# Output projection ahead of the q/k projection on TensorE, and bank copies ahead of exponentials and turned probs on ScalarE

## The diff under test

On TensorE `project_out` goes ahead of `project_qk` in each slot. On ScalarE `other_work` (the copies out of the general banks) stands right behind the penalties in all slots; the exponentials and `copy_turned` follow, with `copy_turned` first in odd slots and last in even ones. The high part of ctx is taken in slot 5 instead of 6, the dense layer's turned input is copied last in slot 5. On GpSimd `low_c` goes ahead of `less_penalty` in slot 6.

```diff
@@ TensorE, body
                 for p in range(PAIRS):
+                    if has_unit(it, p - 5):
+                        project_out(it, p, 5)
                     if p < 6 and has_unit(it, p + 2):
                         project_qk(it, p)
                     if p == 7 and has_unit(it, 8):
                         project_qk(it, 6)
-                    if has_unit(it, p - 5):
-                        project_out(it, p, 5)
                     if p % 2 == 0 and has_unit(it, p - 4):
                         times_v(it, p, 4)
@@ ScalarE, other_work
                 if has_batch(it, -2):
-                    if p == 5:
-                        empty(it, ("ft",), copy_to(rounded_t[:].rearrange("p t c k -> p (t c k)")), dt=BF16)
                     if p == 6:
                         empty_ffn(it, 0)
                         empty_ffn(it, 1)
@@ ScalarE, body
                     if p == 5 and has_batch(it, 1):
                         high_part(xt_hi, xt, x_high)
-                    if p == 6 and has_batch(it, 1):
-                        high_part(ct_hi, ct, c_high)
...
                     if p == 7 and has_unit(it, 9):
                         empty_qk(it, 7)
-                    if p in (2, 4, 5, 6) and has_unit(it, p - 2):
+                    other_work(it, p)
+                    if p == 5 and has_batch(it, 1):
+                        high_part(ct_hi, ct, c_high)
+                    if p % 2 == 1 and has_unit(it, p - 2):
                         copy_turned(it, p, 2)
-                    if p in (2, 4, 5):
-                        other_work(it, p)
                     if has_unit(it, p - 1):
                         exponentials(it, p, 1)
-                    if p not in (2, 4, 5):
-                        other_work(it, p)
-                    if p not in (2, 4, 5, 6) and has_unit(it, p - 2):
+                    if p == 5 and has_batch(it, -2):
+                        empty(it, ("ft",), copy_to(ffn_in[:, 1]), dt=BF16)
+                    if p % 2 == 0 and has_unit(it, p - 2):
                         copy_turned(it, p, 2)
@@ GpSimd, body
                     if has_unit(it, p - 1):
                         max_bias_of(it, p, 1)
+                    if p == 6 and has_batch(it, 1):
+                        pool.wait_ge(c_high, it + 2)
+                        low_c()
+                    if has_unit(it, p - 1):
                         less_penalty(it, p, 1)
                     if p == 5 and has_batch(it, 1):
                         pool.wait_ge(x_high, it + 2)
                         low_x()
-                    if p == 6 and has_batch(it, 1):
-                        pool.wait_ge(c_high, it + 2)
-                        low_c()
```

## What the kernel has to compute

```python
def attn(index, memory, Wq, Wk, Wv, W_proj, b_proj):      # once per batch
    q, k, v = (einsum('bte,hed->bhtd', a, W) for a, W in ((index, Wq), (memory, Wk), (memory, Wv)))
    scores = where(causal, q @ k.T * HEAD ** -0.5, -inf)
    thresh = top_k(scores, 25)[0][..., -1:]
    att = softmax(where(scores >= thresh, scores, -inf))
    return (att @ v).transpose(0, 2, 1, 3).reshape(b, t, 1024) @ W_proj + b_proj

x = x + tanh(g_xattn[0]) * attn(layernorm(x), ctx, Wq, Wk, Wv, W_proj, b_proj)
y = fp8(layernorm(x).astype(bf16)) @ fp8(kernel)           # bf16 result, plus bias
x = x + tanh(g_ffn[0]) * y
```

## The kernel as it stood

| what | value |
|---|---|
| time, median of 3 | 2640.58 us (2632.55 to 2640.81) |
| profiled execution: its own time, span | 2648.19 us, 2646.4 us |
| busy: TensorE, VectorE, GpSimd, ScalarE | 2318.0, 2013.6, 1710.7, 1681.7 us |
| mean granted TensorE clock | 0.95 |
| chain that ended last, by engine | TensorE 79%, ScalarE 10%, VectorE 5% |
| VectorE idle for ScalarE's scores (L627), 800 to 2000 us | 243.0 us |
| w_out load (L690), median from issue to landing | 3.2 us |
| output projection of a unit (L517), six matmuls | 1.4 us at full clock |

### Profiler output for the unedited kernel

How to read it: one execution, slowest core, us unless ns; L and a number is a source line. 1 busy time by engine, 2 the same in 40 slices (tenths; PEclk the granted TensorE clock), 3 DMA queues, 4 the chain that set the end, 5 groups by cost and what they waited for, 6 DMA issues and landing times.

```text
span 2646.4 us, 78791 instructions
## 1 busy us (share of the span) xinstructions
PE 2318.0 (88%) x26081; PEld 1995.9 (75%) x26112; DVE 2013.6 (76%) x10283; ACT 1681.7 (64%) x5174; POOL 1710.7 (65%) x2641
## 2 busy tenths in 40 slices
PE   6879889889888889988898898898888899888894
PEld 5767777778777778777777777787777777777783
DVE  6887867777777787777777777787777877777883
ACT  5656666666666675666666666665666656666763
POOL 4556656676666676667666666766666756676765
PEclk9989999999999999999999999999999999999997
DMA  4222222222222122222222222222221222222222
GB/s 143 96 73 71 83 77 78 74 81 89 74 89 82 65 89 90 73 74 87 75 90 81 82 73 78 78 89 77 87 82 65 89 86 77 82 82 72 81 74 79
DMA packets 81008, 216.33 MB, mean 82 GB/s; under 512 B 7088, under 2 KB 13872, under 8 KB 80560
## 3 DMA queue, kind: packets, MB, share of 16 engines
q10 hardware_dynamic: 35712, 130.04, 14.1%
q1 hardware_dynamic: 44848, 80.62, 9.1%
HBM read 189.66 MB, written 20.97 MB: 80 GB/s over the span
## 4 chain that ended last, share of the span: by engine, by line
PE 79%; ACT 10%; DVE 5%; issue 3%; POOL 2%; DMA 0%; ACTq 0%; another core or an unknown queue 0%; POOLq 0%; DVEq 0%
PE ps_g L383 31%; PE ps_g L408 13%; PE ps_y L517 13%; PE ps_x L496 7%; PE ps_s L444 5%; PE ps_t L470 3%; ACT prob L639 2%; ACT prob_t L660 2%; PE ps_g L535 2%; PE ps_x L477 2%; ACT prob L650 2%; DVE top L833 2%; DVE rest L841 2%; PE ps_g L416 1%; PE ps_s L459 1%
## 5 line engine op out<-in xcount | busy, mean ns | idle before, releaser
L833 DVE MAX8 top<-rest 128x8 f32<-128x256 f32 (+6 forms) x2688 | 683.3, 310 | 0.0
L965 POOL TENSOR_SCALAR prob<-prob,row_inv 128x256 f32<-128x256 f32 (+7 forms) x1024 | 398.7, 407 | 415.4 <-DVE row_inv L815 415.4
L833 DVE MAX8 top<-scores 128x8 f32<-128x256 f32 (+7 forms) x1024 | 244.4, 298 | 496.8 <-ACT scores L627 494.3
L1010 POOL TENSOR_TENSOR prob<-scores,prob 128x288 f32<-128x288 f32 (+2 forms) x512 | 430.1, 861 | 264.0 <-ACT prob L639 263.9
L383 PE MATMUL ps_g<-xt_hi,wq_hi 128*128 128x256 f32 x1024 | 333.6, 326 | 246.9 <-ACT dense L727 110.3
L841 DVE MATCH_REPLACE8 rest<-top,rest 128x256 f32<-128x256 f32 (+6 forms) x1792 | 534.4, 309 | 0.0
L650 ACT ACTIVATE prob<-prob,max_bias 128x256 f32<-128x256 f32 (+7 forms) x1024 | 418.7, 420 | 56.1 <-POOL prob L1010 55.1
L383 PEld LDWEIGHTS ps_g<-xt_hi,wq_hi 128*128 128x128 f32 x1024 | 212.4, 207 | 274.0 <-ACT dense L727 117.2
L601 ACT COPY qk_pair<-ps_g 128x512 f32<-128x512 f32 x256 | 150.5, 588 | 412.0 <-PE ps_g L383 412.0
L517 PE MATMUL ps_y<-w_out,head_hi 128*128 128x512 f32 x1024 | 371.8, 404 | 6.5 <-DMA w_out<-w_out_kept 4.8
L639 ACT ACTIVATE prob<-scores,thr_bias 128x256 f32<-128x256 f32 (+7 forms) x1024 | 348.1, 433 | 9.3 <-DVE thr_bias L845 9.2
(11 more groups left out here) (113 smaller groups left out, 5801.6 us busy)
## 6 DMA issues: line engine op xcount, KB each, us to landing
w_out<-w_out_kept ACTq DMA_DIRECT2D x248, 512.0 KB, 3.2
x_in<-in_x SPq DMA_DIRECT2D x32, 512.0 KB, 3.7
x_in<-in_ctx SPq DMA_DIRECT2D x32, 512.0 KB, 4.1
res<-in_x SPq DMA_DIRECT2D x32, 512.0 KB, 3.9
out<-res SPq DMA_DIRECT2D x32, 512.0 KB, 4.2
w_out_kept<-w_out SPq DMA_DIRECT2D x8, 512.0 KB, 2.9
ffn_in<-in_L_xattn_W_proj SPq DMA_DIRECT2D x8, 256.0 KB, 4.1
res<-in_L_xattn_Wq SPq DMA_DIRECT2D x3, 512.0 KB, 6.1
```

The lines of the kernel that those rows point to most:

```text
L833: found[j] = step(nc.vector.max(top[:, b, n, 8 * r:8 * r + 8], found_in(r, j)))
L965: return nc.gpsimd.tensor_scalar(out_, in_, a, b, ALU.mult, ALU.mult)
L1010: nc.gpsimd.tensor_tensor(at, scores[:, lo:lo + n], at, ALU.subtract).then_inc(kept_done, 1)
```

## Timing with the edit

The kernel now needs 7.1% less time.

The changed kernel takes 2449.44 us (median of 4 runs, 2444.62 to 2456.36) against 2638.97 us before (median of 4, the three times of the table in front among them): a ratio of 0.9288, with a 95% interval of 0.9258 to 0.9317. The profiled execution spans 2454.6 us.

What follows compares the result with a forecast made beforehand. TensorE was taken to bound the kernel, busy 71.9 of 79.3 us a batch. Terms 3.8 + 3.2 + 1.6 - 1.5 = 7.1 us over some 30 batches made 213 us, so about 2430 us, range 2380 to 2530.

Steps and rivals of the forecast that it cites:

- The 3.8 us wait for the dense copy goes: Front of slot 7: dense copies start near 1229.4 instead of 1231.8, 1.4 us of output projection fills in; 3.8 us gained.
- The clock behind the wait comes back, 3.2 us a batch: Behind the long wait in slot 7: granted clock of 0.61 for 8.1 us returns to full, 3.2 us gained.
- The waits in slots 3 and 5 go for 3.4 us and w_out loads cost 1.8 us: TensorE's bank waits in slots 3 and 5 go; new w_out load waits cost 0.9 us each, leaving 1.6 us gained.
- 1.5 us a batch lost to late exponentials in odd slots: Odd slots: exponentials wait for turned probs; with slot 5's late FFN return copy and low_c's crossing, 1.5 us lost.
- the way in which the forecast could have turned out slower: Slots 1, 3, 7: exponentials 3 us later each, 9 us reach TensorE, clock low again: about 2660 us; slower had chance 0.08.
- the forecast's idle terms: TensorE's idle time per batch: 3.8 us for the dense copy plus 1.6 in slots 3 and 5, less 1.5 lost.
- the clock's term: TensorE's slow stretch behind the dense wait: 8.1 x (1 - 0.61), 3.2 us a batch gained.
- Thirty full batches at 7.1 us: Whole kernel: net gain of 7.1 us a batch over some 30 full batches, 213 us in all.

## Review

### Why the prediction held, and where its terms missed

The main cause of the 7.1%: in slot 6 ScalarE copies the dense layer's bank out right behind the penalties, near 2.4 us earlier than before, so that TensorE no longer stands still 3.8 us at the front of slot 7 and its clock stays up behind it. With ScalarE's and GpSimd's order changed and TensorE's as before, the kernel took 2462.55 us, 178 of the 190 us: the wait was 0.9 us and the clock 1.00 behind all 29 of them, where it had been 0.68 in the mean. That is 2.9 us less idle time a batch, and by the granted clock 2.6 us more (TensorE's busy time fell by less, 49 us or 1.6 a batch); earlier copies for slots 3 and 5 took off another 1.6 us of idle time. With ScalarE's slot 6 alone put back in the changed kernel, the wait and in part the low clock came back, and the kernel took 2613.36 us against 2449.44. Not all of these 164 us are that slot's order, since the exponentials then also wait 2.3 us for GpSimd, whose order stayed changed: with ScalarE and GpSimd both as before it took 2521.72 us. The forecast was 2430 us, with a range of 2380 to 2530.

- **The 3.8 us wait for the dense copy goes.** Right: it is gone from TensorE's waits. But the forecast credited both halves of the change, and they overlap. ScalarE's and GpSimd's new order alone gave 2462.55 us (ratio 0.932), TensorE's alone 2521.72 us (0.956), both 2449.44 us (0.929). The output projection had 1.4 us of work to fill it with; with the bank emptied earlier only 0.9 us of wait was left there.
- **The clock behind the wait comes back, 3.2 us a batch.** The mechanism is right, the size was too large. It was taken from one stretch at a granted 0.61; over all 29 such stretches of 8.0 us the mean was 0.68, 2.6 us, and low clock showed up again behind loop edges. TensorE's busy time fell by (143.72 - 139.85) / 2 = 1.9 us a batch, both taken together.
- **The waits in slots 3 and 5 go for 3.4 us and w_out loads cost 1.8 us.** Nearly right: 33.3 us of such waits in 1200 us of the profile is 2.0 us a batch, some 1.5 of them in slots 3 and 5 and the rest in slots 7 and 1. The mechanism, a load issued only when the product with v is done, was tested: with the load issued ahead of the head copies the kernel took 2402.18 us, and no wait for a load showed.
- **1.5 us a batch lost to late exponentials in odd slots, passed on by VectorE and GpSimd.** This step failed. In slots 1 and 3 the exponentials started 1.9 us later than before, and VectorE never waited for them: it waits for exponentials once a batch, in slot 6, for 1.0 us where it was 0.7. With the exponentials put ahead of the turned probs in slots 1, 3 and 7 they started 0.8 us earlier in slots 1 and 3, and the kernel took 2452.71 us, the same. So VectorE's slack took the delay. This also answers the way in which the forecast could have turned out slower, with 3 us of delay in each of slots 1, 3 and 7: it was 1.9 us in two of them and none in slot 7, and none reached TensorE.
- **Missed: the loop edge.** At the start of a pass TensorE stands still 2.5 us in the mean of thirteen edges where it was 1.9, and the clock was below full behind nine of them where it was behind two, which costs 1.3 us a pass instead of 0.3. That is about 0.8 us a batch. The forecast was worked out from one batch, 1222.20 to 1301.50 us, that has no edge in it. In the mean of five passes TensorE's idle time fell by (16.7 - 6.3) / 2 = 5.2 us a batch, where the forecast's idle terms make 3.8 + 1.6 - 1.5 = 3.9, and its busy time by 1.9, where the clock's term is 3.2: two errors of 1.3 us that cancelled. That the sum came out so near is luck.
- **Thirty full batches at 7.1 us.** Between the first and the thirteenth loop edge lie 24 batches, and they gained 162 us, 6.8 each. The ten iterations outside gained 29.5 us together, since at the ends the pipeline is only partly filled. This is most of the gap between the forecast 213 us and the measured 190.

### What to carry to other kernels

Where an in-order engine empties a buffer that the bounding engine waits for, put that copy ahead of work whose consumer has slack; look at which wait is long enough to be followed by a low clock, and shorten that one first. Two changes aimed at one wait do not add: time each alone. When work is moved to the front of its slot, move its loads ahead by as much; by the Trainium skill, page "DMA: Bandwidth & Descriptors", section "Rules for kernel authors", one issues the DMA early and waits on its semaphore late, and the 47 us that the kernel gained with its w_out load issued earlier agree.

### What the runs showed of the hardware

The clock behind an idle time of TensorE did not go by its length alone. Behind waits of 0.9 us (29, with ScalarE's and GpSimd's order alone changed) and 1.7 us (those of slots 3 and 5 in the full batches of the kernel before) it stayed at 1.00, full speed of 2.4 GHz; behind the 29 waits of 3.8 us it averaged 0.61 to 0.68 over the next 8.0 us in 24 and 0.79 to 0.81 in five, a part of each at 1.2 GHz. Between these it went both ways. Counted between 200 and 2300 us of all eight profiles (some of the stretches of 8.0 us hold a second idle time), it was below full behind 3 of 301 idle times of 0.8 to 1.75 us, 9 of 20 up to 2.0 us, 44 of 59 of 2.6 to 3.1 us, and all 42 above 3.75 us. The two edges below, of the changed kernel, came after idle times of 2.67 us and 1.60 us, but behind idle times of 2.67 and 2.80 us at two other edges of that kernel it was 1.00 too.

```profile
core 0: us, PE busy (x) PEld busy (x) DVE busy (x) ACT busy (x) POOL busy (x), PEclk, DMA share, GB/s
1227.30:1235.30 8.00, 8.00 (x87) 7.16 (x88) 5.19 (x19) 1.03 (x2) 1.89 (x4) 0.79 0.20 73
1372.93:1380.93 8.00, 8.00 (x100) 7.11 (x101) 6.04 (x25) 3.27 (x11) 2.72 (x6) 1.00 0.31 98
```

A pass of the loop costs TensorE an idle time that no semaphore in the profile explains, in every kernel timed here. TensorE's timeline at one edge, before and then after (in brackets the idle time ahead):

```profile
1164.40 0.38 PE L383 MATMUL ps_g<-xt_hi,wq_hi 128*128 128x256 f32 x1 [1.73 <-issue]
```

```profile
1227.30 0.49 PE L517 MATMUL ps_y<-w_out,head_hi 128*128 128x512 f32 x1 [2.67 <-issue]
```

The Trainium skill, page "Runtime: NRT & Kernel Launch", section "Instruction fetch mechanics", states that a taken branch whose target lies outside the instruction pages at hand stalls until the page is fetched. The idle time sits at the loop's taken branch, behind some 3,270 matmuls and weight loads of a pass, and it stayed at 2.6 to 2.9 us at twelve of thirteen edges when the q/k projection was put first behind it; no run here shows the fetch itself.
